# High parts of three weights by rounding transfers, two groups' squares on VectorE, fewer filler matmuls and new orders at the head of a macaron block

### What is the reference?

```
x = x + 0.5 * ffn(layernorm(x));  x = x + attn(layernorm(x));  x = x + 0.5 * ffn(layernorm(x))
ffn(x):  xr, xk = mu * x + (1 - mu) * x_prev      (mu_r, mu_k; x_prev is x one token earlier)
         out = sigmoid(xr @ W_r.T) * (square(relu(xk @ W_k.T)) @ W_v.T)          256 -> 256
attn(x): q, k = elu(x @ W_Q.T) + 1, elu(x @ W_K.T) + 1;  v = x @ W_V.T           8 heads of 64
         S = g * S + outer(k_t, v_t);  z = g * z + k_t;  o_t = (q_t S) / (q_t z + 1e-6)
         y = (o * sigmoid(x @ W_g.T + b)) @ W_O.T
```

### What does the change do?

The high parts of the weights g, v and o are no longer made by ScalarE: GpSimd issues transfers that load each weight a second time from memory and round it on the way (`w_cast`). All four factors of a half move: transposed values are stored halved (`turned` has scale 0.5, the mixing takes `half_mu`), so relu, square and the gate's tanh need none, and the half of `W_O` goes into the denominator. The first group's previous-token share of the key is read from the stored halves instead of from PSUM. The squares `0b` and `1` go from ScalarE to VectorE. `warm` goes from 12 + 8 + 7 to 13 + 5 + 0. The heads of all orders are rearranged, the `powers` among them. `diff` and `squared` are new functions that no order calls.

```diff
 PE_ORDER = """
-warm:12 turn:0 warm:8 ffn_k:0a ffn_k:0b turn:1 warm:7 ffn_r:0 ffn_v:0a ffn_v:0b turn:2 ffn_k:1 ffn_r:1 ffn_v:1
-b_turn:0 turn:3 ffn_k:2 q:0 g:0 q:1 g:1 k:0 ffn_r:2 ffn_v:2 k:1 ffn_k:3 ffn_r:3 v:0 scores:0 k:2 g:2 q:2 k:3 state:0
+warm:1 warm:12 turn:0 warm:3 warm:2 ffn_k:0a turn:1 ffn_k:0b ffn_r:0 ffn_v:0a ffn_v:0b turn:2 ffn_k:1 ffn_r:1 ffn_v:1
+b_turn:0 turn:3 ffn_k:2 ffn_r:2 q:0 k:0 g:0 ffn_k:3 q:1 g:1 k:1 ffn_v:2 ffn_r:3 v:0 scores:0 k:2 g:2 q:2 k:3 state:0
 within:0 scores:1 across:0 ffn_v:3 g:3 q:3 v:1 v:2 v:3 state:1 within:1 q:4 scores:2 across:1 k:4 k:5 state:2 within:2
 scores:3 across:2 q:5 q:6 project:0 v:4 scores:4 within:3 state:3 k:6 project:1 across:3 state:4 k:7 g:4 within:4
 scores:5 v:5 v:6 across:4 state:5 q:7 project:2 project:3 turn:4 within:5 scores:6 g:5 across:5 scores:7 v:7 state:6
...
 ACT_ORDER = """
-decays:0 rests:0 prev_k:0 w_high:fk w_high:fr turned:0 relu:0a prev_r:0 w_high:fv turned:1 relu:0b prev_k:1 square:0b
-prev_r:1 w_high:k ffn_gate:0 w_high:q turned:2 prev_k:2 prev_r:2 relu:1 square:1 b_norm:0 ffn_gate:1 mix_k_high:2
-w_high:g x_high:0 turned:3 prev_r:3 prev_k:3 q_neg:0 relu:2 q_exp:0 square:2 gates:0 mix_r_high:2 q_neg:1
-square_high:2 q_exp:1 k_neg:0 gates:1 mix_k_high:3 k_exp:0 w_high:v ffn_gate:2 mix_r_high:3 w_high:o k_neg:1 k_exp:1
-x_high:1 relu:3 square:3 square_high:3 values:0 ffn_gate:3 k_neg:2 k_exp:2 gates:2 q_neg:2 q_exp:2 b_norm:2 k_neg:3
-k_exp:3 gates:3 q_neg:3 q_exp:3 x_high:2 values:1 values:2 b_norm:3 values:3 y_high:0 q_neg:4 q_exp:4 k_neg:4 k_exp:4
-x_high:3 k_neg:5 k_exp:5 q_neg:5 q_exp:5 q_neg:6 q_exp:6 values:4 y_high:1 k_neg:6 k_exp:6 k_neg:7 y_high:2 k_exp:7
...
+rests:0 w_high:fk decays:0 turned:0 prev_k:0 prev_r:0 w_high:fr w_high:fv relu:0a turned:1 prev_r:1 relu:0b prev_k:1
+ffn_gate:0 w_high:k w_high:q turned:2 prev_k:2 relu:1 prev_r:2 mix_k_high:2 b_norm:0 ffn_gate:1 mix_r_high:2 x_high:0
+turned:3 prev_r:3 relu:2 prev_k:3 mix_r_high:3 square:2 mix_k_high:3 ffn_gate:2 q_neg:0 q_exp:0 k_neg:0 k_exp:0
+gates:0 relu:3 square_high:2 q_neg:1 q_exp:1 square:3 square_high:3 k_neg:1 gates:1 k_exp:1 x_high:1 values:0
+ffn_gate:3 k_neg:2 k_exp:2 gates:2 q_neg:2 q_exp:2 b_norm:2 k_neg:3 k_exp:3 gates:3 q_neg:3 q_exp:3 x_high:2 values:1
+values:2 b_norm:3 values:3 y_high:0 q_neg:4 q_exp:4 k_neg:4 k_exp:4 x_high:3 k_neg:5 k_exp:5 q_neg:5 q_exp:5 q_neg:6
...
 DVE_ORDER = """
-stats:0a stats:0b moments:0 norm:0a norm:0b stats:1 mix_k:0a moments:1 mix_k:0b w_low:fk norm:1 gammas:0 stats:2
-mix_r:0a mix_r:0b moments:2 square:0a mix_k:1 norm:2 mix_r:1 ffn_out:0a ffn_out:0b stats:3 b_stats:0a moments:3
-b_stats:0b b_moments:0 mix_r:2 mix_k:2 norm:3 w_low:q mix_k_low:2 ffn_out:1 first_low:0 mix_r:3 mix_k:3 b_stats:1
-b_moments:1 q_phi:0 powers:0 square_low:2 q_phi:1 b_norm:1 b_flip:1 k_phi:0 w_low:v ffn_out:2 k_flip:0 k_phi:1
-k_flip:1 x_low:1 w_low:o residual:2 b_stats:2 mask:0 mask:1 b_moments:2 k_phi:2 k_decay:0 masked:0 q_phi:2 s_add:0
+stats:0a stats:0b moments:0 norm:0a norm:0b gammas:0 stats:1 moments:1 mix_k:0a mix_k:0b norm:1 mix_r:0a mix_r:0b
+stats:2 powers:0 square:0a moments:2 mix_r:1 square:0b mix_k:1 norm:2 ffn_out:0a ffn_out:0b stats:3 b_stats:0a
+b_stats:0b b_moments:0 mix_k:2 square:1 moments:3 mix_r:2 mix_k_low:2 norm:3 w_low:k ffn_out:1 first_low:0 w_low:q
+mix_r:3 mix_k:3 w_low:g b_stats:1 b_moments:1 q_phi:0 k_phi:0 w_low:o b_norm:1 b_flip:1 k_flip:0 q_phi:1 w_low:v
+k_phi:1 ffn_out:2 k_flip:1 x_low:1 b_stats:2 mask:0 mask:1 b_moments:2 k_phi:2 k_decay:0 masked:0 q_phi:2 s_add:0
...
 POOL_ORDER = """
-rstd:0 rstd:1 rstd:2 w_low:fr residual:0a residual:0b rstd:3 b_rstd:0 w_low:fv w_low:g residual:1 w_low:k mix_r_low:2
-b_rstd:1 mix_k_low:3 mix_r_low:3 q_decay:0 q_decay:1 b_rstd:2 square_low:3 s_decay:1 s_decay:2 k_decay:1 residual:3
-q_decay:2 b_rstd:3 x_low:2 q_decay:3 s_decay:3 s_decay:4 k_decay:2 q_decay:4 s_decay:5 x_low:3 k_decay:3 y_low:0
...
+rstd:0 rstd:1 w_low:fr rstd:2 residual:0a residual:0b w_low:fk b_rstd:0 rstd:3 w_cast:g mix_r_low:2 w_cast:v w_cast:o
+residual:1 mix_k_low:3 b_rstd:1 w_low:fv square_low:2 mix_r_low:3 q_decay:0 q_decay:1 residual:2 b_rstd:2 square_low:3
+s_decay:1 s_decay:2 k_decay:1 residual:3 q_decay:2 b_rstd:3 x_low:2 q_decay:3 s_decay:3 s_decay:4 k_decay:2 q_decay:4
+s_decay:5 x_low:3 k_decay:3 y_low:0 s_decay:6 y_low:1 s_decay:7 k_decay:4 q_decay:5 s_decay:8 s_decay:9 k_decay:5
...
+        def rounded(n):
+
+            return s_wh[n], 16 if n in CAST else 1
+
         def w_low(eng, n):
-            eng.wait_ge(s_wh[n], 1)
-            if factor[n] == 1.0:
-                eng.tensor_tensor(wl[n][:, :, :], staged(n), wh[n][:, :, :].bitcast(F32), ALU.subtract).then_inc(s_wl[n], 1)
-            else:
-                eng.scalar_tensor_tensor(wl[n][:, :, :], staged(n), factor[n], wh[n][:, :, :].bitcast(F32),
-                                         ALU.mult, ALU.subtract).then_inc(s_wl[n], 1)
+            eng.wait_ge(s_w[n], 16)
+            eng.wait_ge(*rounded(n))
+            eng.tensor_tensor(wl[n][:, :, :], staged(n), wh[n][:, :, :].bitcast(F32), ALU.subtract).then_inc(s_wl[n], 1)
...
+        def relued(j, half):
+
+            return RELUS.index((j,) if half is None else (j, half)) + 1
...
+            def w_cast(n):
+
+                pool.wait_ge(s_w[n], 16)
+                pool.dma_start(wh[n][:, :, :], w_d[n]).then_inc(s_wh[n], 16)
...
             def rests(_=None):
                 act.wait_ge(s_small, 16)
-                act.activation(rest[:, :], small[:, 0:2 * KT], ACT.Copy, bias=1.0, scale=-1.0).then_inc(s_rest, 1)
+                act.activation(shares[:, 0, :], small[:, 0:2 * KT], ACT.Copy, bias=1.0, scale=-1.0).then_inc(s_rest, 1)
+                act.activation(shares[:, 1, :], small[:, 0:2 * KT], ACT.Copy, scale=0.5).then_inc(s_rest, 1)
...
             def turned(j, half=None):
                 g, _ = group(j)
                 k = parts(half)
                 act.wait_ge(*filled("turn", j))
-                if j == 0:
-                    act.wait_ge(s_mix["k"], done(0))
                 if j >= NG:
                     for m in "kr":
-                        act.wait_ge(s_prev[m], done(j - 3))
+                        act.wait_ge(s_mix[m], done(j - 3))
                 act.activation(xt[:, k, 1 + g * GT:1 + (g + 1) * GT], tile("turn", j)[:, :].rearrange("p (k t) -> p k t", k=KT)[:, k, :],
-                               ACT.Copy).then_inc(s_turned, worth(half))
+                               ACT.Copy, scale=0.5).then_inc(s_turned, worth(half))
 
...
             def previous(m, j, half=None):
 
                 g, _ = group(j)
-                share = restk if m == "k" else restr
-                act.wait_ge(*(filled("turn", 0) if m == "k" and j == 0 else (s_turned, done(j, half))))
+                act.wait_ge(s_turned, done(j, half))
                 act.wait_ge(s_rest, 1)
-                act.wait_ge(s_const, 11)
-                if 2 <= j < 2 + DIRECT[m]:
-                    act.wait_ge(*filled("ffn_" + m, j - 2))
-                elif j >= 2:
-                    act.wait_ge(s_mixl[m], done(split_before(m, j - 2)))
+                act.wait_ge(s_const, 10)
+                free_mix(act, m, j)
                 for k in range(KT)[parts(half)]:
-                    if j or m == "r":
-                        last = act.activation(mix[m][j % 2][:, k, :], xt[:, k, g * GT:(g + 1) * GT], ACT.Copy, scale=share[:, k:k + 1])
-                    else:
-                        last = act.activation(mix[m][0][:, k, 1:GT], tile("turn", 0)[:, k * GT:(k + 1) * GT - 1], ACT.Copy, scale=share[:, k:k + 1])
+                    last = act.activation(mix[m][j % 2][:, k, :], xt[:, k, g * GT:(g + 1) * GT], ACT.Copy, scale=rest[m][:, k:k + 1])
                 last.then_inc(s_prev[m], worth(half))
...
-                if 2 <= j < 2 + DIRECT["v"]:
-                    act.wait_ge(*filled("ffn_v", j - 2))
-                elif j >= 2:
-                    act.wait_ge(s_ksl, done(split_before("v", j - 2)))
+                free_square(act, j)
                 act.activation(ksq[j % 2][:, d, :], tile("ffn_k", j, half)[:, :].rearrange("p (d t) -> p d t", d=KT)[:, d, :],
-                               ACT.Relu, scale=0.25).then_inc(s_relu, worth(half))
+                               ACT.Relu).then_inc(s_relu, 1)
 
             def square(j, half=None):
 
                 d = parts(half)
-                act.wait_ge(s_relu, done(j, half))
+                act.wait_ge(s_relu, relued(j, half))
                 if earlier(j, half):
                     act.wait_ge(s_ks, earlier(j, half))
...
-                dve.tensor_scalar(den[:, :, :], num[:, :, :, DK], DEN_EPS, None, ALU.add).then_inc(s_den, 1)
+                dve.tensor_scalar(den[:, :, :], num[:, :, :, DK], DEN_EPS, 2.0, ALU.add, ALU.mult).then_inc(s_den, 1)
...
-                pe.wait_ge(s_wh[w], 1)
+                pe.wait_ge(*rounded(w))
```

(130 more changed lines are left out.)

### What did one profiled run look like?

How to read it: one execution, slowest core, us unless ns; L and a number is a source line. 1 busy time by engine, 2 the same in 40 slices (tenths; PEclk the granted TensorE clock), 3 DMA queues, 4 the chain that set the end, 5 groups by cost and what they waited for, 6 DMA issues and landing times.

```text
span 133.0 us, 4711 instructions; the slowest of 8 cores (132.5 to 133.0 us)
## 1 busy us (share of the span) xinstructions
PE 127.4 (96%) x1786; PEld 118.3 (89%) x1786; DVE 108.3 (81%) x247; ACT 95.1 (71%) x193; POOL 74.1 (56%) x108
## 2 busy tenths in 40 slices
PE   6998999999999999999999999999999999999990
PEld 6977887999998999879999899799979899999990
DVE  0568889799899999907899768959989996898973
ACT  3188989997998781797645536593979718889930
POOL 5231585797382266973694297429919296224420
PEclk9999999999999999999999999999999999999999
DMA  3999910000022302361214420261202000000314
GB/s 120 192 323 280 358 70 7 2 0 5 20 59 63 102 0 64 92 155 34 59 50 98 122 63 2 63 150 51 66 14 57 18 5 0 0 5 0 117 64 136
DMA packets 10678, 10.27 MB, mean 77 GB/s; under 512 B 1312, under 2 KB 9248, under 8 KB 10656
## 3 DMA queue, kind: packets, MB, share of 16 engines
q1 hardware_dynamic: 10368, 9.84, 27.0%
q10 hardware_dynamic: 288, 0.14, 0.4%
HBM read 4.47 MB, written 1.05 MB: 41 GB/s over the span
## 4 chain that ended last, share of the span: by engine, by line
PE 81%; DVE 1%; ACT 1%; issue 0%; DVEq 0%
PE ring L999 63%; PE ps_num L1173 4%; PE ring L1195 3%; PE ps_qk L1135 3%; PE ps_num L1145 3%; PE ring L1035 2%; PE ring L1079 1%; PE ring L1204 1%; DVE fout L853 1%; DVE X L470 0%; ACT ksq L656 0%; ACT ksq L647 0%; DVEq L851 0%
## 5 line engine op out<-in xcount | busy, mean ns | idle before, releaser
L545 POOL TENSOR_TENSOR Sd<-S,power 128x260 f32<-128x260 f32 x14 | 9.5, 681 | 13.2 <-DVE S L920 13.2
L787 DVE BATCH_NORM_STATS2 bn<-X 128x6 f32<-128x256 f32 x24 | 9.0, 414 | 3.8 <-DMA X<-x 3.6
L534 POOL TENSOR_TENSOR rs<-ve,m_half 128x2 f32<-128x2 f32 x12 | 8.8, 740 | 2.6 <-DVE ve L797 1.9
L532 POOL TENSOR_TENSOR ve<-mv,ln_eps 128x2 f32<-128x2 f32 x10 | 2.0, 196 | 14.7 <-DVE mv L793 14.3
L492 POOL TENSOR_TENSOR yl<-yg,yh 128x512 fp32r<-128x512 f32 (+1 forms) x6 | 7.3, 1211 | 4.9 <-ACT yh L728 4.9
L484 POOL TENSOR_TENSOR qd<-phi_q,power 128x512 f32<-128x512 f32 x8 | 9.6, 1196 | 0.5 <-DVE phi_q L881 0.3
L451 POOL TENSOR_TENSOR mixl_r<-mix_r,mixh_r 128x512 fp32r<-128x512 f32 (+1 forms) x5 | 6.4, 1283 | 5.8 <-issue 3.9
L1023 PE MATMUL ps_num<-blank 128*128 128x128 f32 x54 | 8.5, 325 | 1.1 <-DVE blank L743 1.1
L690 ACT ACTIVATE ex_k<-ring 128x512 f32<-128x512 f32 x8 | 4.8, 596 | 6.5 <-PE ring L999 6.4
L920 DVE TENSOR_TENSOR S<-Sd,ring 128x260 f32<-128x260 f32 x14 | 5.9, 420 | 4.2 <-POOL Sd L545 3.4
L707 ACT ACTIVATE gate<-ring,half_b 128x256 f32<-128x256 f32 x16 | 6.6, 468 | 3.5 <-PE ring L999 3.3
(11 more groups left out here) (155 smaller groups left out, 443.3 us busy)
## 6 DMA issues: line engine op xcount, KB each, us to landing
kt<-raw_ SPq DMA_DIRECT2D x16, 128.0 KB, 2.6
yt<-raw_ SPq DMA_DIRECT2D x24, 64.0 KB, 2.1
out<-X SPq DMA_DIRECT2D x8, 128.0 KB, 1.8
X<-x SPq DMA_DIRECT2D x3, 256.0 KB, 7.0
xn_f<-xn_f SPq DMA_DIRECT2D x12, 64.0 KB, 2.2
phi_k<-w_k SPq DMA_DIRECT2D x1, 512.0 KB, 9.1
phi_q<-w_q SPq DMA_DIRECT2D x1, 512.0 KB, 9.9
qd<-w_v SPq DMA_DIRECT2D x1, 512.0 KB, 10.5
```

Of the source, the lines that this page charges most:

```text
L534: pool.tensor_tensor(rs[:, at_, :], ve[:, at_, :], m_half[:, :], ALU.pow).then_inc(s_rstd[key], 1)
L545: pool.tensor_tensor(Sd[:, :, :], S[n % STATES][:, :, :], power[:, :, HALF:HALF + 1].to_broadcast((P, PT, V1)), ALU.mult).then_inc(s_Sd, 1)
L787: last = dve.bn_stats(bn[:, at_, z, :], X[:, Z * g + z, :])
```

### How long did it take before?

| what | before |
|---|---|
| time, median of 3 runs | 135.33 us (135.01 to 135.51) |
| the profiled execution's own time | 135.1 us |
| its span, slowest core | 133.0 us |
| granted TensorE clock, mean of each core | 0.995 to 1.000 |
| TensorE busy | 127.4 us (96%), 1,786 matmuls |
| VectorE busy | 108.3 us (81%) |
| ScalarE busy | 95.1 us (71%) |
| GpSimd busy | 74.1 us (56%) |

### What was predicted before the run?

TensorE was taken as the bound, busy 127.4 of 133.0 us. VectorE's 1.7 us more against 1.2 us closed, then 0.7 us regained, put group 3's turn 0.2 us earlier: 135.1 us, range 133.8 to 136.6.

### Faster or slower?

Run time stayed within half a per cent, up by 0.41%.

The changed kernel took 135.89 us (median of 5 runs, 135.79 to 136.06) against 135.36 us before: ratio 1.0041, 95% interval 1.0023 to 1.0060. It is slower by about 0.5 us. The profiled execution took 135.79 us, its slowest core had a span of 134.0 us. In the later session of the experiments the kernel before took 135.32 us (median of 19 runs, 135.11 to 136.21); seven more of its executions, in which two or more cores had a mean granted clock of 0.82 to 0.84 and the time was 148.4 to 149.7 us, are left out of every comparison.

The account below looks back on a forecast made before the run.

Parts of the forecast that it names:

- slow scans of the powers: Danger on VectorE: two scans take 1.4 us each, VectorE is 1.5 to 2 us late at group 3's turn, time 136.9 us.
- Where the end is set: TensorE's unbroken run of products begins at group 3's turn, 23.32 us before; only its start and new waits behind it count.
- VectorE's sum: Work added on VectorE before group 2's normalization: 1.1 + 0.86 + 0.39 - 0.68, or 1.7 us more.
- What sets the group 2 transpose: The turns of groups 2 and 3 on TensorE were said to wait for VectorE's normalizations, the first ending at 15.71 us.
- the 0.7 us that ScalarE's shorter list and the square on VectorE were to win back: Behind group 2's normalization, some 0.7 us regained, so that group 3's turn lands near 23.1 us, 0.2 us earlier.
- The powers: Four scans on VectorE before group 2's normalization, taken at 1.1 us together because GpSimd has nothing to do then.
- Group 2's normalization: On VectorE, expected to end at about 16.2 us, 0.5 us later than before.
- The filler: Most of TensorE's 1.57 us of filler before the first gate product goes; that product can start at about 11.2 us, not 13.26.
- the named risk: A granted clock that falls in the new gap before the first key product would likewise give 136.9 us.
- The transfers: Rounding transfers move 1.5 MB while queues are empty, weights wanted only from about 30 us; no wait expected.

### Why was the prediction wrong?

**The outcome.** A little faster, 135.1 us, was forecast; 0.5 us slower came, 135.89 us. Main cause: on three of the eight cores of the traced execution GpSimd's low part of the gate weight (the weight less its rounded high part) starts from 0.02 us before to 0.40 us after VectorE's group 1 normalization, a pair of operations. One of the two halves then ends only 0.15 us behind GpSimd's operation; the pair takes 1.72 to 1.81 us instead of 0.73 us. In the four executions without a trace one to three cores have the same long spans. With one wait that keeps the two apart the changed kernel takes 134.82 us instead of 135.89 us; with the two put beside each other in the kernel before, that one goes from 135.32 to 136.08 us. Two misses offset each other in part: without the collision the change would have gained 0.50 us (134.82 against 135.32 us) and not 0.2 us, and the collision, which no term held, cost 1.07 us. That the time still lies in the forecast range of 133.8 to 136.6 us is no merit of its sum; the slower times in it were put down to slow scans of the powers or a fallen clock.

**Where the end is set: right.** The forecast said that the time hangs on the start of the group 3 transpose, 23.32 us before, and on new waits behind it. It starts at 23.9 to 24.25 us on the three colliding cores, whose spans are 133.6 to 134.0 us, and at 22.46 to 22.90 us on the others, whose spans are 132.1 to 132.7 us, and behind it TensorE waits for nothing that the trace shows. The rest of the span is 109.6 to 109.9 us, and was 109.5 to 109.7 us before.

**The failed step: a term missing in VectorE's sum.** The prediction added and took away operations at their usual times, and named as danger slow scans of the powers or a fallen clock. The group 1 normalization, which the change didn't touch, was not in the sum. What moved was its neighbour: the low part used to come behind GpSimd's power for group 2, at 13.97 us, and now stands ahead of it and starts as soon as ScalarE has rounded the weight, at 9.85 to 10.50 us. The clue was in a row that the forecast used: the group 2 pair took 1.21 us before, when all undisturbed pairs take 0.73 us, with that low part at 13.97 to 15.24 us beside it. The row was read for its end and not for its length. GpSimd's row before:

```profile
13.97 1.27 POOL L430 TENSOR_TENSOR wl_fr<-raw_,wh_fr 128x512 fp32r<-128x512 f32 x1
```

**What sets the group 2 transpose: the second failed step.** The forecast held that the transposes of groups 2 and 3 wait for VectorE's normalizations. TensorE before:

```profile
14.99 1.89 PE L1079 MATMUL ring<-raw_,ksq 128*128 128x256 f32 x8
16.71 0.60 PE L1035 MATMUL ring<-ident,xn_f 128*128 128x128 f32 x4
```

The group 2 normalization had ended at 15.71 us, and the transpose started 1.0 us later, directly behind the value product. TensorE's own list set it, and VectorE had 1.0 us to spare. In the changed kernel the normalization still ends 0.38 us ahead of that transpose on core 2, one of the undisturbed cores (15.43 and 15.81 us). So VectorE's end was not what held the transpose, and the 0.7 us that ScalarE's shorter list and the square on VectorE were to win back behind it did not come: from the group 2 to the group 3 transpose it was 6.61 us before and is 6.65 us on core 2.

**The powers: right in kind, smaller in size.** The four scans were put at 1.1 us because GpSimd would be idle; it was, and they took 0.81 or 0.82 us together. Before, beside GpSimd, they took a median of 0.61 us each and 1.4 us at worst.

**Group 2's normalization: too late in the forecast.** It was to end at 16.2 us, 0.5 us later than before. On the five undisturbed cores it ended at 15.43 to 15.88 us, and before at 15.34 to 15.83 us, so it came no later: its own pair is 0.5 us shorter, 0.73 instead of 1.21 us, because it too is no longer beside the low part. On core 5 it ended at 17.18 us.

**The filler: its effect was seen at the gate product and then given away.** The forecast let the first gate product start at about 11.2 us (it started at 11.73 us on core 2) and expected VectorE to swallow the gain, so that 0.2 us were left. VectorE did take a part of it, at another place. The first value product takes 2.51 us instead of 1.89 us, as its second half now waits for the half square that moved to VectorE. Core 2, VectorE:

```profile
13.59 0.41 DVE L888 TENSOR_TENSOR ksq<-ring,ksq 128x256 f32<-128x256 f32 x1
```

With the collision out of the way, putting the filler back takes the kernel from 134.82 to 135.80 us: the removal is worth about 1 us. What the rest of the change is worth follows from the same run: with the wait and as much filler as before 135.80 us stand against 135.32 us of the kernel before, a loss of 0.1 to 0.6%. Where that is lost is not shown in full; a part lies behind the group 3 transpose, where this kernel needs 109.8 to 110.4 us and the one before 109.5 to 109.7 us.

**The clock: the named risk came, as an addition.** It fell to 0.50 (1.2 GHz) at about 11 us on two of the three colliding cores, behind the gap of 1.3 us ahead of the key product and during the wait for the late pair, and cost 0.65 us there. Alone it doesn't carry the result: core 3 kept 1.000 and had 133.6 us.

**The transfers: right for TensorE, with one wait on VectorE.** The three rounding transfers took GpSimd 0.81, 0.57 and 0.54 us to issue and landed 3.7 to 5.2 us later, and no wait of TensorE on them appears. They were wanted a little sooner than the forecast's 30 us: VectorE made the low part of the attention's gate weight `W_g` from 27.2 us on core 2. DMA moved 1.58 MB more, in a stretch with next to no traffic before (0 to 20 GB/s). In the traced execution of the kernel with the one wait, VectorE waited 0.52 us for the transfer of `W_O` on one core; its next normalization then met two GpSimd operations, and that core's span was 133.8 us against 132.2 to 132.7 us.

The Trainium skill, page "SBUF — State Buffer", section "SBUF: two separate sides", says of the port pair that VectorE and GpSimd share: whichever starts first gets it "for the whole instruction; the other fully blocks"; on VectorE's side this holds for operations in a mode that uses both ports and, against a GpSimd operation that reads SBUF, for those with two SBUF inputs. The runs agree: the caught half (one SBUF source, SBUF destination) ends 0.15 us behind GpSimd's operation and not part of the way, VectorE's gate mix, which has one source in SBUF and one in PSUM, takes 0.87 us beside GpSimd and 0.86 us alone, and where VectorE is first it is GpSimd that is longer, 1.33 to 1.41 instead of 1.26 us. The runs show the blocking; they do not show the ports.

### What carries over to other kernels?

When an order is changed, list for every engine pair that can block each other what now runs side by side, not only what each engine has to do: the step that pays may be one that the change never touched. An operation that takes longer than its equals in the same trace (1.21 against 0.73 us) may be in a collision, which is to be found before either side is moved. Before an engine is called the limit, look at what the waiting step starts behind: the group 2 transpose started 1.0 us after the normalization it was said to wait for. And on eight cores a race between two engines that is lost on one core in four is lost in nearly every run (ten of the 40 spans of five runs were long here, at least one in each): compare the spans of all cores first, and if they fall into two kinds, compare one core of each before comparing with the kernel before.

### What was not expected of the hardware?

- The outcome turns within 0.1 us: a lag of 0.40 us of GpSimd's low part behind the start of the pair of normalizations gave a pair of 1.81 us, a lag of 0.46 us one of 0.74 us and a low part of 1.41 instead of 1.26 us. With the lag of 0.40 us the second half's record starts at 9.78 us, 0.07 us ahead of the low part's, and it still waited.
- The worst pair was 2.69 us, at the normalization of the second attention group, on one core of the changed kernel with the one wait: two GpSimd operations in a row (1.55 and 1.34 us) caught one half each, 3.7 times the usual 0.73 us. On all eight cores of the changed kernel one half is caught there (1.70 to 1.72 us for the pair); TensorE didn't wait for it.
- Cores that run the same program with private data differ by some tenths of a us in when their first transfers land (the group 1 statistics started at 7.00 to 7.79 us). Which core loses changes from run to run; that the landing picks it is not shown, as two cores whose statistics both started at 7.25 us fell into different kinds.
